# Two new-key transposes merged into one, masks moved to another engine, and the start's angle tables built in halves

**Profile.** How to read it: one execution, slowest core, us unless ns; L and a number is a source line. 1 busy time by engine, 2 the same in 40 slices (tenths; PEclk the granted TensorE clock), 3 DMA queues, 4 the chain that set the end, 5 groups by cost and what they waited for, 6 DMA issues and landing times.

```text
span 2401.4 us, 59468 instructions
## 1 busy us (share of the span) xinstructions
PE 2300.1 (96%) x15361; PEld 2066.1 (86%) x15361; DVE 1873.7 (78%) x6237; ACT 1139.9 (47%) x2726; POOL 1118.8 (47%) x1335
## 2 busy tenths in 40 slices
PE   3799999999999999999999999999999999999996
PEld 3689999998889999999898999999888999999981
DVE  6587778778788778777878778877878877877767
ACT  3344444444554444444454444444445444444445
POOL 2354445445455445444545444544545544544450
PEclk7899999999999999999999999999999999999999
DMA  7777777778877777777777777777887767767753
GB/s 239 220 217 215 223 211 217 205 218 237 241 228 219 217 213 220 208 223 219 242 228 222 214 222 209 217 206 216 240 235 232 213 203 211 206 198 207 204 163 127
DMA packets 723785, 516.60 MB, mean 215 GB/s; under 512 B 82368, under 2 KB 648784, under 8 KB 723664
## 3 DMA queue, kind: packets, MB, share of 16 engines
q1 hardware_dynamic: 539296, 310.91, 44.7%
q0 software_dynamic: 37408, 134.78, 18.6%
q10 hardware_dynamic: 146960, 69.53, 10.3%
HBM read 475.59 MB, written 39.32 MB: 214 GB/s over the span
## 4 chain that ended last, share of the span: by engine, by line
PE 75%; DVE 10%; SPq 5%; issue 4%; ACT 2%; DMA 2%; ACTq 2%; POOL 0%; DVEq 0%; POOLq 0%
PE pF L1220 29%; PE pO L1312 16%; PE pS L1220 13%; PE pPT L1293 8%; PE pO L1313 4%; SPq L356 3%; DVE PB L940 3%; PE pQ L1265 2%; PE pPN L1294 2%; DVE QU L985 1%; DVE MASK L927 1%; DVE QU L974 1%; ACTq L356 1%; ACT PB L738 1%; SPq L352 1%
## 5 line engine op out<-in xcount | busy, mean ns | idle before, releaser
L738 ACT ACTIVATE PB<-PB,BIAS 128x544 f32<-128x544 f32 x512 | 384.2, 750 | 673.1 <-DVE BIAS L940 672.5
L1312 PEld LDWEIGHTS pO<-PTS,VV 128*128 128x128 f32 x4096 | 525.6, 192 | 85.6 <-DVE OTL L923 54.9
L940 DVE CUSTOM_DVE_ANT_0 PB<-pS,MASK 128x544 f32<-128x544 f32 x512 | 369.8, 722 | 285.5 <-PE pS L1220 276.3
L1312 PE MATMUL pO<-PTS,VV 128*128 128x128 f32 x4096 | 548.1, 277 | 36.7 <-DVE OTL L923 35.6
L604 POOL DMA_INDIRECT VV<-in_vc,IDXC x256 | 267.6, 1045 | 555.3 <-PE pO L1313 356.8
L1220 PE MATMUL pS<-KK,QTH 128*128 128x288 f32 (+1 forms) x2048 | 457.0, 312 | 2.1 <-POOL KK L618 1.2
L625 POOL TENSOR_TENSOR RSTD<-RV,EXPO 128x4 f32<-128x4 f32 (+1 forms) x192 | 181.8, 947 | 456.0 <-DVE RV L978 456.0
L1293 PE MATMUL pPT<-IDENT,PB 128*128 128x128 f32 x2048 | 334.6, 286 | 2.7 <-DVE PB L955 2.4
L637 POOL TENSOR_TENSOR QU<-QU,TAB 128x512 f32<-128x512 f32 (+1 forms) x192 | 266.8, 1390 | 143.1 <-DVE QU L985 135.2
L1220 PE MATMUL pF<-WH,XH 128*128 128x512 f32 x768 | 315.1, 410 | 17.8 <-DVE WL L923 13.7
L1220 PEld LDWEIGHTS pS<-KK,QTH 128*128 128x128 f32 x2048 | 322.2, 191 | 3.0 <-issue 2.8
(11 more groups left out here) (109 smaller groups left out, 3847.2 us busy)
## 6 DMA issues: line engine op xcount, KB each, us to landing
KK<-kd SPq DMA_DIRECT2D x3088, 64.0 KB
KK<-kd ACTq DMA_DIRECT2D x1008, 64.0 KB
accd<-ACC SPq DMA_DIRECT2D x64, 256.0 KB, 3.4
XR<-in_xT SPq DMA_DIRECT2D x63, 256.0 KB
kd<-KOUT SPq DMA_DIRECT2D x25, 512.0 KB, 3.3
ACC<-accd SPq DMA_DIRECT2D x48, 256.0 KB
STAGE<-in_wqkv SPq DMA_DIRECT2D x13, 512.0 KB
KIN<-in_kT SPq DMA_DIRECT2D x25, 256.0 KB, 3.8
```

What stands on the lines that cost most here:

```text
L738: nc.scalar.activation(PB[:, u % 2, :], PB[:, u % 2, :], ACT.Exp, bias=BIAS[:, u:u + 1], scale=-1.0, accum_out=RSUM[:, u:u + 1]).then_inc( ...
L940: nc.vector.tensor_tensor_reduce(out=PB[:, u % 2, :], in0=pSC, in1=MASK[:, u // 2 % 2, :], scale=-SCALE, scalar=3e38, op0=ALU.add, op1=ALU ...
L1312: mm(pO[:, 0:P], VV[:, b, k, hk * D:(hk + 1) * D], PTS[:, u % 2, k, :], start=(k == 0), stop=False)
```

**Old kernel.**

| what | before |
|---|---|
| time, median of 3 runs | 2403.85 us (2399.98 to 2407.19) |
| the profiled execution's own time | 2403.28 us |
| its span | 2401.4 us |
| TensorE busy | 2300.1 us (96%) |
| VectorE busy | 1873.7 us (78%) |
| ScalarE busy | 1139.9 us (47%) |
| new-key transposes (L1294) | 512 |
| masks on VectorE (L927) | 256, 161.1 us |
| TensorE busy from 200 to 2340 us | 2113.70 of 2140 us, granted clock 1.00 |
| TensorE busy from 0 to 60, and from 60 to 120 us | 23.37 and 43.21 us, granted clock 0.77 and 0.86 |

**Task.**

```python
x = x + _L0_cond_ref(x, Wq, Wk, Wv, Wo, q_norm_w, k_norm_w, k_cache, v_cache, block_table, cache_seqlens)
x = x + _L1_cond_ref(x, session_ids, channel_counts, seq_lens, W_sess, b_sess, W2, b2)
...
    q = _rope(_rmsnorm(q, q_norm_w), pos)          # pos = cache_seqlens + token
    k = _rope(_rmsnorm(k, k_norm_w), pos)
    kc = k_cache[block_table].reshape(bsz, L, HK, D)
    vc = v_cache[block_table].reshape(bsz, L, HK, D)
    k_all = jnp.concatenate([kc, k], axis=1)
    v_all = jnp.concatenate([vc, v], axis=1)
    valid_c = jnp.arange(L)[None, :] < cache_seqlens[:, None]
    valid = jnp.concatenate([valid_c, jnp.ones((bsz, seqlen), dtype=bool)], axis=1)
    scores = jnp.einsum('bqhd,bkhd->bhqk', q, k_all) * SCALE
    scores = jnp.where(valid[:, None, None, :], scores, -1e+30)
    probs = jax.nn.softmax(scores, axis=-1)
    o = jnp.einsum('bhqk,bkhd->bqhd', probs, v_all)
    return jnp.einsum('bse,de->bsd', o.reshape(bsz, seqlen, HQ * D), Wo)
```

**Change tried.** The masks are computed on ScalarE, as a positive number to be added, and VectorE's scale changes its sign with the query norm weights. There is one mask in place of two, with zeros on both sides, so that new keys can stand behind the cached keys or ahead of them. The probabilities of a sequence's two heads lie so that their new keys are neighbours; one transpose of 64 columns, second in the row of the odd unit, turns both, and VectorE copies both parts in the even unit that follows. The even unit's masked scores now wait for that transpose, since they overwrite what it reads, and the product with the values waits for the copy. At the start the angles are built in two halves, the second one later; the first half's table goes to DRAM ahead of the key loads, half of the first sequence's keys are loaded by ScalarE's queue, and the table of the second tile is loaded before the keys of the third sequence.

```diff
-                nc.vector.tensor_scalar(MASK[:, b % 2, 0:L], RAMP[:, :], LENB[:, bass.ds(t * BT + b, 1)], 0.0,
-                                        ALU.add, ALU.min).then_inc(v_mask, 1)
+                nc.scalar.activation(MASK[:, S:S + L], RAMP[:, :], ACT.Relu, bias=LENB[:, bass.ds(t * BT + b, 1)], scale=-1.0)\
+                    .then_inc(a_mask, 1)
...
+                    if u in MASK_AT:
+                        b = MASK_AT[u]
+                        if b:
+                            mask(t, b)
+                        elif ahead or nxt:
+                            mask(t + 1 if ahead else 0, 0)
...
             def masked(T, u):
 
                 dve.wait_ge(t_s, done(T, u))
-                dve.wait_ge(v_mask, T * BT + (u // 2 + 1))
-
+                dve.wait_ge(a_mask, T * BT + (u // 2 + 1))
+                if u % 2 == 0 and not (known(T) == 0 and u == 0):
+
+
+                    dve.wait_ge(t_pn, T * BT + u // 2)
                 dve.sem_inc(v_step, 1)
-                nc.vector.tensor_tensor_reduce(out=PB[:, u % 2, :], in0=pSC, in1=MASK[:, u // 2 % 2, :], scale=-SCALE, scalar=3e38, op0=ALU.add, op1=ALU.min,
+                nc.vector.tensor_tensor_reduce(out=probs(u), in0=pSC,
+                                               in1=MASK[:, (0 if u % 2 == 0 else S):][:, 0:KEYS], scale=SCALE, scalar=3e38, op0=ALU.add, op1=ALU.min,
                                                accum_out=BIAS[:, u:u + 1]).then_inc(v_max, 1)
...
             def pn(T, u):
 
-                dve.wait_ge(t_pt, done(T, u))
+
+                dve.wait_ge(t_pn, T * BT + (u + 1) // 2)
                 u %= UN
                 b = u // 2
-                nc.vector.tensor_copy(PN[b * S:(b + 1) * S, u, :], pPN[0:S, 0:P]).then_inc(v_pn, 1)
+                for hk in range(2):
+                    nc.vector.tensor_copy(PN[b * S:(b + 1) * S, u - 1 + hk, :],
+                                          pPN[(1 - hk) * S:(2 - hk) * S, 0:P]).then_inc(v_pn, 1)
...
-                    if not (first and u < 1):
+                    if u % 2 == 0 and not (first and u < 1):
                         pn(T, u - 1)
-                    if u % 2:
-                        if ahead or u < UN - 1:
-                            mask(T, t, u // 2 + 1)
-                        elif nxt:
-                            mask(T + 1, 0, 0)
...
                     pe.wait_ge(a_pt, done(T, u - 1))
-                    pe.wait_ge(v_pn, done(T, u - 1))
+                    if u % 2:
+                        pe.wait_ge(v_pn, done(T, u - 2))
                 for k in range(BLK):
-                    turn(pPT[:, k * P:(k + 1) * P], PB4[:, u % 2, k, :], IDENT[:, :])
-                turn(pPN[0:S, 0:P], PB[:, u % 2, L:KEYS], IDENT[:, :]).then_inc(t_pt, 1)
+                    last = turn(pPT[:, k * P:(k + 1) * P], cached(u, k), IDENT[:, :])
+                    if k == 0 and u % 2:
+
+
+                        turn(pPN[0:2 * S, 0:P], PB[:, L:L + 2 * S], IDENT[:, :]).then_inc(t_pn, 1)
+                last.then_inc(t_pt, 1)
...
                 if wait_p:
 
                     pe.wait_ge(a_pt, done(T, u))
-                    pe.wait_ge(v_pn, done(T, u))
+                pe.wait_ge(v_pn, done(T, u))
...
-            angles(0, 1)
+            angles(0, NT // 2)
...
             squares(0, 0)
             squares(0, 1)
             normalise(0, 0)
+            normalise(0, 1)
             squares(0, 2)
-            normalise(0, 1)
-            angles(0, NT)
             qtl(0, 0, 0)
             normalise(0, 2)
             qtl(0, 1, 0)
-            xl(1)
-
-
-            dve.wait_ge(a_sin, 4)
+            angles(NT // 2, NT // 2)
+
+
+            dve.wait_ge(a_sin, 6)
             link(nc.vector.memset(PN[:, :, :], 0.0))
             qtl(0, 2, 0)
+            xl(1)
...
+            trig_out(0)
             sp.wait_ge(v_xl, 1)
             load_x(sp, 1)
             sp.wait_ge(v_place, NP)
             sp.wait_ge(d_kd, CHUNKS * 16)
-            for b in range(BT - 1):
-                load_k(sp, 0, 0, b, 0, NPP)
+            load_k(sp, 0, 0, 0, 0, NPP // 2)
+            load_k(sp, 0, 0, 1, 0, NPP)
+            trig_out(1)
             for i in range(2):
-                sp.wait_ge(a_sin, 3 + i)
-                sp.dma_start(tabd[:, :, 1 - i, :].rearrange("t p f -> p t f"),
-                             TRIG[:, i, :].rearrange("p (t f) -> p t f", f=HALF)).then_inc(d_tabs[i], 16)
+                sp.wait_ge(d_tabs[i], 32)
+
+
+            sp.wait_ge(g_rope, 3)
+            load_tab(1)
+            sp.sem_inc(s_step, 1)
+            load_k(sp, 0, 0, 2, 0, NPP)
```

More of the change, by code:

```diff
@@ L31 @@
 AHEAD = CHUNKS
+MASK_AT = {1: 1, 3: 2, 5: 3, 7: 0}
+PLACES_K = NPP + 2
 UN = 2 * BT
@@ L78, in cond_resid_kernel @@
         XH, XL = sb("XH", [P, CH, P], F32R), sb("XL", [P, CH, P], F32R)
-        KK = sb("KK", [P, BT, SLOTS_K, 2, 2, S], F32R)
+        KK = sb("KK", [P, BT, PLACES_K, 2, 2, S], F32R)
         VV = sb("VV", [P, BT, BLK, VC])
@@ L84, in cond_resid_kernel @@
         PLACE = sb("PLACE", [B, NP * NPP], I32)
-        PB = sb("PB", [P, 2, KEYS])
-        PB4 = PB[:, :, 0:L].rearrange("p i (n k) -> p i k n", k=BLK)
+        PB = sb("PB", [P, 2 * KEYS])
         PTS = sb("PTS", [P, 2, BLK, P])
@@ L99, in cond_resid_kernel @@
         QN, U, V = QU[:, 0:QC + KC], QU[:, QC + KC:2 * (QC + KC)], QU[:, 2 * (QC + KC):]
-        MASK = sb("MASK", [P, 2, KEYS])
+        MASK = sb("MASK", [P, S + KEYS])
         ACC = sb("ACC", [P, HID])
@@ L131, in cond_resid_kernel @@
         Z = VF[:, 3072:4096].rearrange("p (i n) -> p i n", i=2)
-        Y = PB[:, :, :].rearrange("p i k -> p (i k)")[:, 0:1024].rearrange("p (i n) -> p i n", i=2)
+        Y = PB[:, 0:1024].rearrange("p (i n) -> p i n", i=2)
         HB = [a.rearrange("p (h n) -> p h n", h=2)
@@ L174, in cond_resid_kernel @@
         d_tabs = [sem(f"d_tabs{i}") for i in range(2)]
-        t_s, t_pt, t_pv, t_qkv, t_op, t_qt = (sem("t_" + n) for n in ("s", "pt", "pv", "qkv", "op", "qt"))
-        a_kh, a_pt, a_exp, a_oth, a_qkv, a_qth, a_xh, a_wh, a_woh, a_sin = (
-            sem("a_" + n) for n in ("kh", "pt", "exp", "oth", "qkv", "qth", "xh", "wh", "woh", "sin"))
+        t_s, t_pn, t_pt, t_pv, t_qkv, t_op, t_qt = (sem("t_" + n) for n in ("s", "pn", "pt", "pv", "qkv", "op", "qt"))
+        a_kh, a_pt, a_exp, a_oth, a_qkv, a_qth, a_xh, a_wh, a_woh, a_sin, a_mask = (
+            sem("a_" + n) for n in ("kh", "pt", "exp", "oth", "qkv", "qth", "xh", "wh", "woh", "sin", "mask"))
         v_kl, v_pn, v_max, v_norm, v_otl, v_rs, v_ss, v_var, v_qn, v_v = (
             sem("v_" + n) for n in ("kl", "pn", "max", "norm", "otl", "rs", "ss", "var", "qn", "v"))
-        v_qtl, v_xl, v_wl, v_wol, v_op, v_mask, v_idx, v_angle, v_own, v_place = (
-            sem("v_" + n) for n in ("qtl", "xl", "wl", "wol", "op", "mask", "idx", "angle", "own", "place"))
+        v_qtl, v_xl, v_wl, v_wol, v_op, v_idx, v_angle, v_own, v_place, v_len = (
+            sem("v_" + n) for n in ("qtl", "xl", "wl", "wol", "op", "idx", "angle", "own", "place", "len"))
         g_rstd, g_u, g_rope, g_new, g_wl, g_wol = (
@@ L315, in by_head, with probs, cached @@
             return ap.rearrange("p (h d) -> p h d", h=n)
+        def probs(u):
+            return PB[:, KEYS:2 * KEYS] if u % 2 == 0 else PB[:, 0:KEYS]
+        def cached(u, k):
+            base = KEYS + S if u % 2 == 0 else 0
+            return PB[:, base:base + L].rearrange("p (n k) -> p k n", k=BLK)[:, k, :]
         def by_half(ap, n):
@@ L355, in load_k @@
             for i, at in enumerate(places):
-                e.dma_start(KK[:, b, lo + i, :, :, :].rearrange("p h l k -> p (h l k)").bitcast(U8),
+                e.dma_start(KK[:, b, 1 + lo + i, :, :, :].rearrange("p h l k -> p (h l k)").bitcast(U8),
                             kd_bytes[bass.ds(at, PAGE_BYTES)].rearrange("(d n) -> d n", d=P)).then_inc(d_k[b], 16)
@@ L434, in _, with trig_out @@
                 store_k(sp, k, kout(k))
+            def trig_out(n):
+                ts = slice(n * (NT // 2), (n + 1) * (NT // 2))
+                for i in range(2):
+                    sp.wait_ge(a_sin, 3 + 2 * n + i)
+                    sp.dma_start(tabd[ts, :, 1 - i, :].rearrange("t p f -> p t f"),
+                                 TRIG[:, i, ts.start * HALF:ts.stop * HALF].rearrange("p (t f) -> p t f", f=HALF))\
+                        .then_inc(d_tabs[i], 16)
+            trig_out(0)
             sp.wait_ge(v_xl, 1)
@@ L452, in _ @@
                 sp.dma_start(SESSC[b * S:(b + 1) * S, :], sess_c[b, :].partition_broadcast(S)).then_inc(e_sess, 16)
-            for i in range(2):
-                sp.wait_ge(d_tabs[i], 16)
             def keys(p, T, t, b, lo=0, hi=NPP):
@@ L489, in tile @@
                 if ahead or nxt:
-                    sp.wait_ge(g_rope, T * 3 + 3)
-                    load_tab(t + 1 if ahead else 0)
+                    if known(T) != 0:
+                        sp.wait_ge(g_rope, T * 3 + 3)
+                        load_tab(t + 1 if ahead else 0)
```

(44 more changed lines are left out.)

**Estimate beforehand.** TensorE was taken to set the pace from about 130 us on. Transposes 26, VectorE's relief 8 and the start 8 sum to 42 us, so 2362 us, shaded to 2364, within 2342 to 2390.

**Outcome.** Faster: a run takes 0.58% less time than it did.

The changed kernel takes 2389.08 us (median of 5 runs, 2385.5 to 2389.53) against 2400.98 us before (5 runs): a ratio of 0.9942, 95% interval 0.9928 to 0.9955. That is 11.9 us less, where 37 us less than the same median were forecast.

A forecast was written before the change was run, and what follows sets the result against it.

The forecast's parts named there:

- a VectorE relieved of its masks: Steady stretch: VectorE loses 256 masks of about 0.5 us, shortening TensorE's waits for its low output part; 8 us net.
- a quicker start: Kernel start: splitting the angles and loading the table earlier gives back 8 us of about 26 us of TensorE waits.
- The price of a transpose: TensorE's stream: one new-key transpose holds its place for 0.12 us, so 256 fewer give 31 us.
- the 5 us set aside for it: TensorE: the 256 remaining transposes load 64 columns and not 32, put at 5 us together.
- straight off the path: TensorE from about 130 us on: the net 26 us from 256 fewer transposes shortens the kernel in full.
- less than half busy: ScalarE: it has room for the masks moved there, so nothing was charged.
- The strongest way to the other side: Even units: waits for transpose and two copies stall TensorE about 0.28 us each, 72 us lost, 2442 us; slower given 0.05.

**Why the prediction was too high in its gain.**

The forecast was 2364 us, with a range of 2342 to 2390 us: 26 us off the path for 256 transposes fewer, 8 us from a VectorE relieved of its masks, 8 us from a quicker start. The direction was right and the measured 2389.08 us lies at the upper edge of the range, but the gain was 11.9 us and not 37 to 40. The main cause of the outcome: of the four transposes that a tile loses, three (0.369 us of an interior tile, one away from the ends of a pair of heads) were a gain; in unit 7 TensorE waits for VectorE, the fourth came back there and in unit 0 as a longer wait, and the masks, moved to ScalarE, delay the split of the next input tile on which unit 0 hangs, which cost 7.4 us of the whole. Relieving VectorE of the masks gave nothing, and the quicker start 5 to 7 us. The 13 tiles around the ends of the pairs and the last one gave nothing either, for a reason that stays open. By the medians: the kernel with the new start and the masks on ScalarE but separate transposes is 7.5 us faster than before (2395.0 against 2402.5), merging the transposes and keeping the masks out of the input split's way takes off another 13.4 us (2381.6), and the delay that the masks cause puts back 7.4 us (2389.1).

**The price of a transpose was right.** It was taken at 0.12 us from the timeline. Units 1, 3 and 5 of an interior tile, which lost one each, are 0.11 to 0.12 us shorter. The merged transpose of 64 columns holds its place as long as one of 32 columns, so the 5 us set aside for it were not spent.

**The step that failed: "straight off the path".** The forecast took TensorE to set the pace in every unit, because it is busy 2113.70 of 2140 us. It does so in units 1 to 5, which went from 21.903 to 21.534 us. Units 6, 7 and 0 took 13.129 us before, and 13.08 to 13.14 us in three kernels with the merged transpose from which the delay of the input split is gone, and 13.10 us with the transposes separate. With the masks put back on VectorE and the merged transposes kept, 33 interior tiles of the last three pairs took 13.12 us there, and 13.11 us before the change; units 1 to 5 of the same tiles went from 21.90 to 21.54 us. So whether units 6, 7 and 0 hold three transposes of new keys or two made no difference. Unit 6 kept its transpose and changed as units 2 and 4 did, by some 0.01 us; the one lost is unit 7's. The rows show who is in the way. In unit 7 of the kernel before, TensorE's product with the values starts right behind VectorE's output part (start us, us, engine, line, operation, count):

```profile
418.18 0.71 DVE L940 CUSTOM_DVE_ANT_0 PB<-pS,MASK 128x544 f32<-128x544 f32 x1
418.82 0.08 DVE L940 DVE_READ_ACCUMULATOR2_ANT BIAS<- 128x1 f32 x1
418.82 0.29 DVE L923 TENSOR_TENSOR OTL<-pO,OTH 128x128 fp32r<-128x128 f32 x1
...
419.16 1.05 PEld L1312 LDWEIGHTS pO<-PTS,VV 128*128 128x128 f32 x8
```

and so it does after, with one transpose less ahead of it:

```profile
411.18 0.72 DVE L993 CUSTOM_DVE_ANT_0 PB<-pS,MASK 128x544 f32<-128x544 f32 x1
...
411.82 0.28 DVE L978 TENSOR_TENSOR OTL<-pO,OTH 128x128 fp32r<-128x128 f32 x1
...
412.22 0.97 PEld L1373 LDWEIGHTS pO<-PTS,VV 128*128 128x128 f32 x8 [0.33 <-issue]
```

The output part ends at 419.11 us in the first and at 412.10 us in the second, and the weights of the product load 0.05 to 0.12 us later. From the start of unit 6's masked scores to the end of this output part VectorE takes 5.63 us before and 5.56 us after, and the masked scores of unit 6 cannot start before its scores are there. After the change they start later still, 1.45 us behind unit 6's first score weights and not 1.32, because they wait for the merged transpose. What TensorE saves within that stretch comes back as a wait. With VectorE's order changed so that the output part comes 0.6 us earlier, unit 7 fell by 0.26 us and unit 0 grew by 0.23 us, so the wait does not hang on that one product. That it is VectorE's run of work in these units which binds was read from the rows. Taking the masks out of it speaks for it only in part. With the transposes separate, unit 7 fell from 4.29 to 4.02 us in the tiles that also split a chunk of keys, but stayed in the others (3.88 and 3.89 us); with them merged it went from 4.06 to 4.05 us.

**The masks: relief where there was no load, and a delay where nobody looked.** The forecast credited VectorE's relief with 8 us net and charged nothing on ScalarE, "less than half busy". Both were wrong. On VectorE a mask filled time in which it waits for the exponential: with the masks moved and the transposes left separate, 47 interior tiles took 1646.1 us against 1646.6 before, and with the transposes merged a tile of the last three pairs took 34.66 us with the masks on VectorE and 34.65 us with them on ScalarE, behind the input split. On ScalarE a mask takes 0.71 us and stands, in unit 7, ahead of the split of the next input tile; VectorE's half of that split waits for it (49.9 us of idle time over 64 tiles, against 0.3 us before), and unit 0's masked scores come behind. With the two exchanged on ScalarE, and nothing else, the kernel took 2381.6 us. An engine's share of busy time said nothing of this; its order did.

The Trainium skill, "ScalarE: Activation LUTs", section "Rules for kernel authors", tells to do `relu` and the like on VectorE and not on ScalarE. The trace agrees: 711 ns on ScalarE against 629 ns on average (487 in the median) on VectorE, and no gain from the move.

**The strongest way to the other side was not what happened.** It was that the even units' scores wait for the merged transpose and that their two copies delay the product, by some 0.28 us each. With that wait taken away the kernel took 2390.5 us, no less than with it. A small part of it is in the rows: the wait delays unit 6's masked scores by 0.13 us. But it puts the division of unit 6 off until GpSimd's gather of the values is nearly over; that division takes 0.50 us with the wait and 0.61 us without it, so the two about cancel. The second copy lies mostly in the wait for the exponential. The product does wait for the copies here and there (7.2 and 13.1 us in the rows of TensorE and its weight loads).

**The start was near.** 8 us were forecast; the first scores come 8.1 us earlier (at 52.3 us before, 44.2 after), and the fourth tile 5.2 us earlier, 7.2 us with the input split ahead of the mask. The wait behind the angles went from 14.8 to 4.2 us, the one that ended with the output part only from 11.6 to 9.4 us. The forecast laid the second one to VectorE's wait of 8.5 us for the table. That wait is gone, but ScalarE now waits 9.7 us for a load of cached keys at the same place, and the output part waits for ScalarE.

**What stays open.** The 13 tiles around the ends of the pairs, where weights and keys of the next pair are split, show no gain (482.3 and 482.8 us), though they lost transposes too: four of 0.12 us in each would be 6 us. The last tile and the second layer took 2.0 us more. Two kernels gained 3 to 5 us around the ends of the pairs by a change of VectorE's or the buffers' order; why was not tested.

**What to carry to other kernels.**

A busy share near 100% says that an engine is full on average, not that it sets the pace in every unit: cut a steady period into its units by start times, find those in which it starts work right behind another engine's result, and count a saving only in the rest. Before work is moved to an engine with time to spare, look at what stands behind it in that engine's order, and put first what another engine is waiting for. Work that fills a wait costs nothing where it is, so moving it gains nothing.

**What was not expected of the hardware.**

A transpose of 64 columns of weights held its place in TensorE's stream for 0.12 us, like one of 32 columns; its weight load took 124 ns in the median against 108.

In the kernel with the masks back on VectorE, that engine paused twice in each turn of the first pair's loop, for 2.1 to 3.5 us each and 29.9 us in all, and in none of the other three pairs did that cost anything like it. The two kernels do nearly the same work, but this one moved more on a queue of kind "instruction"; the row of its profile's page (packets, MB, share) and that of the changed kernel:

```profile
q14 instruction: 124, 1.02, 0.1%
```

```profile
q14 instruction: 100, 0.81, 0.1%
```

From 210 to 560 us, in the first pair's loop, the trace has 21 packets of this queue, and that of the changed kernel none. Some start at 432.1 and 437.6 us, near the two pauses that end at 436.03 and 439.55 us, so the pauses are likely loads of the engine's program at the turn of a loop; no run isolated that. The Trainium skill, "Runtime: NRT & Kernel Launch", section "Instruction fetch mechanics", says that a taken branch out of the pages held makes the engine wait for a fetch; these pauses would be of that kind. Here the pauses came with an edit of a few instructions in the loop, and cost three times what the change itself gained.
